# Two pairs of neighbouring norms computed from one variance each, and one ScalarE table set for all norms

**Profile.** How to read it: one execution, slowest core, us unless ns; L and a number is a source line. 1 busy time by engine, 2 the same in 40 slices (tenths; PEclk the granted TensorE clock), 3 DMA queues, 4 the chain that set the end, 5 groups by cost and what they waited for, 6 DMA issues and landing times. The chain is left out here.

```text
span 1816.8 us, 24123 instructions
## 1 busy us (share of the span) xinstructions
PE 1428.7 (79%) x8982; PEld 732.5 (40%) x8982; DVE 1020.0 (56%) x1809; ACT 695.4 (38%) x1194; POOL 576.5 (32%) x602
## 2 busy tenths in 40 slices
PE   6868755988968999699546995799999757689983
PEld 3345522433333444344223442444444332256542
DVE  3699746677642222577335673255556355478945
ACT  2344331666720000377213773133434321255420
POOL 1477704353312110331103211543331300146741
PEclk7789976789969999899667897799999969889985
DMA  3000010000020000100001001000000000000000
GB/s 99 0 1 0 1 43 1 1 1 1 1 74 0 0 0 0 49 1 1 9 0 48 1 1 43 1 1 2 2 1 2 2 26 1 6 1 2 2 3 23
DMA packets 17234, 20.57 MB, mean 11 GB/s; under 512 B 7819, under 2 KB 13179, under 8 KB 16488
## 3 DMA queue, kind: packets, MB, share of 16 engines
q1 hardware_dynamic: 17128, 19.13, 3.5%
HBM read 17.94 MB, written 1.05 MB: 10 GB/s over the span
## 5 line engine op out<-in xcount | busy, mean ns | idle before, releaser
L1697 DVE CUSTOM_DVE_ANT_0 P<-P,L2f_mask 128x128 f32<-128x128 f32 (+3 forms) x256 | 118.4, 520 | 122.9 <-PE P L1602 122.9
L955 DVE TENSOR_REDUCE L0f_nm<-P 128x2 f32<-128x768 f32 (+3 forms) x88 | 97.4, 1119 | 53.7 <-PE P L862 53.6
L1820 PE MATMUL P<-L0m_hm,L0m_w 128*128 128x512 f32 x256 | 112.5, 599 | 2.7 <-POOL L0m_hm L1782 2.6
L1673 ACT ACTIVATE L2f_prob<-P 128x1024 f32<-128x1024 f32 x80 | 80.6, 1024 | 73.3 <-PE P L1614 73.3
L911 ACT ACTIVATE L0f_prob<-P 128x512 f32<-128x512 f32 x160 | 87.1, 605 | 36.9 <-PE P L873 35.5
L1533 POOL TENSOR_SCALAR_AFFINE_SELECT L2f_prob<-L2f_prob 128x512 f32<-128x512 f32 x64 | 39.8, 635 | 162.6 <-ACT L2f_prob L1673 162.6
L1602 PE MATMUL P<-L2f_ks,L2f_qs 48*128 48x512 f32 (+3 forms) x512 | 91.0, 467 | 0.3 <-DVE L2f_nm L1697 0.3
L1614 PE MATMUL P<-L2f_qs,L2f_ks 49*128 49x256 f32 (+3 forms) x512 | 84.5, 444 | 3.1 <-DVE L2f_nm L1697 2.3
L2123 POOL TENSOR_TENSOR L3x_exm<-L3x_exm,L3x_rec 128x2048 f32<-128x2048 f32 x16 | 72.3, 4529 | 22.7 <-DVE L3x_rec L2297 22.7
L1203 PE MATMUL P<-ident,L0x_pv 128*128 128x128 f32 x384 | 53.6, 304 | 29.0 <-POOL L0x_pv L1121 29.0
L1820 PEld LDWEIGHTS P<-L0m_hm,L0m_w 128*128 128x128 f32 x256 | 49.1, 192 | 65.0 <-issue 62.9
(11 more groups left out here) (584 smaller groups left out, 3344.2 us busy)
## 6 DMA issues: line engine op xcount, KB each, us to landing
L0m_w<-in_L0m_w SPq DMA_DIRECT2D x1, 2048.0 KB, 8.4
L0f_va<-in_L0f_va SPq DMA_DIRECT2D x3, 512.0 KB, 5.2
in_xt<-in_x SPq DMA_DIRECT2D x1, 1024.0 KB
L0x_segi<-in_segb SPq DMA_DIRECT2D x1, 1024.0 KB, 5.2
L0m_w<-in_L0m_w SPq DMA_DIRECT2D x1, 1024.0 KB, 10.3
out<-out_o SPq DMA_DIRECT2D x4, 256.0 KB, 2.5
L1x_va<-in_va SPq DMA_DIRECT2D x3, 256.0 KB, 3.1
L1x_vr<-in_vr SPq DMA_DIRECT2D x3, 256.0 KB, 4.0
```

Of the source, the lines that this page charges most:

```text
L955: nc.vector.tensor_reduce(S.nm[:, qt, first:first + 2 * many].rearrange("p (i e) -> p e i", e=2), P[:, bank:bank + 2, 0:many * width].rear ...
L1673: nc.scalar.activation(S.prob_of(b, g)[:, at:at + 2, :], P[:, bank:bank + 2, :], ACT.Exp).then_inc(*S.act_done.up())
L1697: m = nc.vector.tensor_tensor_reduce(out=at, in0=at, in1=mask[:, T - width:T], scale=1.0, scalar=-3.0e38, op0=ALU.add, op1=ALU.max, accum_ ...
L1820: m = mm(P[:, bank, :], lhs, hm[:, e, :], start=e == 0, stop=e == E - 1)
```

**Starting point.**

| what | value |
|---|---|
| time, median of 3 runs (range) | 1816.59 us (1812.44 to 1817.01) |
| profiled execution: own time, span | 1818.55 us, 1816.8 us |
| busy: PE, DVE, ACT, POOL | 79%, 56%, 38%, 32% |
| mean granted TensorE clock | 0.863 |
| ScalarE table loads, 1283 ns each | 12 at L225 (Ln), 12 at L228 (Exp), 1 at L148 |
| Tanh activations | 36 at L1844 (experts), 4 at L1979 (tree) |

**Computes.**

```python
def _layernorm(x, axis=-1, eps=1e-05):
    m = jnp.mean(x, axis=axis, keepdims=True)
    v = jnp.var(x, axis=axis, keepdims=True)
    return (x - m) / jnp.sqrt(v + eps)

x = x + _L0_ffn_ref(_layernorm(x), ...)   # _attn begins with _layernorm(x, ln1_w, ln1_b), eps 1e-5
x = x + _L2_ffn_ref(_layernorm(x), ...)   # begins with _rmsnorm(x, w_ln1), eps 1e-5
```

**Change tried.** The norm pairs `n0f` + `n0a` and `n2f` + `n2a` become one phase each, `phase_norm_twice`. The centred x has a mean of zero, so the second norm's variance is v / (v + eps), and its factor times the first one is 1 / sqrt(v (1 + eps) + eps^2). ScalarE takes both factors from the variance, two Ln and two Exp per batch in turn; VectorE writes the second norm (`dst2`) and GpSimd the first (`dst`). Every norm phase begins with a preload of one table set for ScalarE; that call is also new in `phase_norm`. The eps tile now holds EPS and EPS squared.

```diff
         @block.scalar
         def _(act):
+            nc.scalar.preload_act_table_set("natural_log_exp_and_others")
 
             for b in range(NB):
                 act.wait_ge(*var_up.at(0, b + 1))
...
+def phase_norm_twice(nc, G, name, src, dst, dst2, gain, bias, fetch, sq, sq2):
+    ph = Phase(nc, name)
+    P = G["P"]
+    step, ld = ph.count("step"), ph.count("ld")
+    given = [v for v in (gain, bias) if v is not None]
+    cols = [ph.sb(f"col{n}", [128, 1]) for n in range(len(given))]
+    gain, bias = ([c[:, 0:1] for c in cols] + [None, None])[:2]
+    mean_up, cent, squared, squared_by_dve, var_up, ln, ln2, rstd, rstd2, scaled, out, out2 = (
+        ph.count(n) for n in ("mean_up", "cent", "squared", "squared_by_dve", "var_up", "ln", "ln2", "rstd", "rstd2", "scaled", "out", "out2"))
+    with nc.Block() as block:
+        @block.sync
+        def _(sp):
+            load_all(sp, ld, [(c[:], v) for c, v in zip(cols, given)])
+            load_all(sp, *fetch)
+        @block.tensor
+        def _(pe):
+            for b in range(NB):
+                nc.tensor.matmul(P[:, b, :], G["mean"][:], src[:, b, :], start=True, stop=True).then_inc(*mean_up.up())
+            for b in range(NB):
+                pe.wait_ge(*(squared_by_dve if b % 2 else squared).at(0, b // 2 + 1))
+                nc.tensor.matmul(P[:, 4 + b, :], G["mean"][:], sq[:, b, :], start=True, stop=True).then_inc(*var_up.up())
+        @block.vector
+        def _(dve):
+            for b in range(NB):
+                dve.wait_ge(*mean_up.at(0, b + 1))
+                nc.vector.tensor_tensor(dst[:, b, :], src[:, b, :], P[:, b, :], ALU.subtract).then_inc(*cent.up())
+                if b % 2:
+                    dve.wait_ge(*cent.at(0, b + 1))
+                    nc.vector.tensor_tensor(sq[:, b, :], dst[:, b, :], dst[:, b, :], ALU.mult).then_inc(*squared_by_dve.up())
+            dve.wait_ge(*ld.at(0, 16 * len(given)))
+            for b in range(NB):
+                dve.wait_ge(*rstd2.at(0, b + 1))
+                dve.wait_ge(*cent.at(0, b + 1))
+                nc.vector.scalar_tensor_tensor(out=dst2[:, b, :], in0=dst[:, b, :], scalar=gain, in1=sq2[:, b, :],
+                                               op0=ALU.mult, op1=ALU.mult).then_inc(*scaled.up())
+                if bias is not None:
+                    dve.wait_ge(*scaled.at(0, b + 1))
+                    nc.vector.tensor_scalar(dst2[:, b, :], dst2[:, b, :], bias, None, ALU.add).then_inc(*out2.up())
+            dve.wait_ge(*scaled.at(0, NB))
+            if bias is not None:
+                dve.wait_ge(*out2.at(0, NB))
+        @block.gpsimd
+        def _(pool):
+            for b in range(0, NB, 2):
+                pool.wait_ge(*cent.at(0, b + 1))
+                nc.gpsimd.tensor_tensor(sq[:, b, :], dst[:, b, :], dst[:, b, :], ALU.mult).then_inc(*squared.up())
+            for b in range(NB):
+                pool.wait_ge(*rstd.at(0, b + 1))
+                pool.wait_ge(*scaled.at(0, b + 1))
+                nc.gpsimd.tensor_tensor(dst[:, b, :], dst[:, b, :], sq[:, b, :], ALU.mult).then_inc(*out.up())
+            pool.wait_ge(*out.at(0, NB))
+        @block.scalar
+        def _(act):
+            nc.scalar.preload_act_table_set("natural_log_exp_and_others")
+            for b in range(NB):
+                act.wait_ge(*var_up.at(0, b + 1))
+                nc.scalar.activation(sq2[:, b, :], P[:, 4 + b, :], ACT.Ln, bias=G["eps"][:, 1:2], scale=1.0 + EPS).then_inc(*ln2.up())
+                nc.scalar.activation(sq[:, b, :], P[:, 4 + b, :], ACT.Ln, bias=G["eps"][:, 0:1]).then_inc(*ln.up())
+                act.wait_ge(*ln2.at(0, b + 1))
+                nc.scalar.activation(sq2[:, b, :], sq2[:, b, :], ACT.Exp, scale=-0.5).then_inc(*rstd2.up())
+                act.wait_ge(*ln.at(0, b + 1))
+                nc.scalar.activation(sq[:, b, :], sq[:, b, :], ACT.Exp, scale=-0.5).then_inc(*rstd.up())
+    ph.done()
...
-    norm((ld, loads), sq=S.prob[0][:, 0:NB, :])
+    norm((ld, loads), sq=S.prob[0][:, 0:NB, :], sq2=S.prob[1][:, 0:NB, :])
...
-        phase_norm(nc, G, "n0f", X, Y)
-        phase_conv_attention(nc, G, D, lambda fetch, sq: phase_norm(nc, G, "n0a", Y, Z, gain=D["L0_ln1_w"], bias=D["L0_ln1_b"], fetch=fetch, sq=sq))
+        phase_conv_attention(nc, G, D, lambda fetch, sq, sq2: phase_norm_twice(nc, G, "n0a", X, Y, Z, D["L0_ln1_w"], D["L0_ln1_b"], fetch, sq, sq2))
...
-        phase_norm(nc, G, "n2f", X, Y)
-        phase_latent_heads(nc, G, D, lambda fetch, sq: phase_norm(nc, G, "n2a", Y, Z, center=False, gain=D["L2_w_ln1"], fetch=fetch, sq=sq))
+        phase_latent_heads(nc, G, D, lambda fetch, sq, sq2: phase_norm_twice(nc, G, "n2a", X, Y, Z, D["L2_w_ln1"], None, fetch, sq, sq2))
...
-    d["eps"] = np.full((128, 2), EPS, f32)
+    d["eps"] = np.broadcast_to(np.array([EPS, EPS * EPS], f32), (128, 2))
```

**Predicted.** The prediction took a serial chain to bound the kernel at both sites, each norm running alone between two barriers. Its terms, 15.3 + 10.2 + 10.3 - 2 = 33.8 us saved, gave 1783 us, between 1775 and 1793.

**After the run.** New time over old: 0.9841, so faster.

| what | before | after |
|---|---|---|
| median, us (range) | 1815.8 (1812.44 to 1817.01) | 1786.33 (1782.72 to 1790.46) |
| profiled execution: own time, span | 1818.55, 1816.8 | 1782.72, 1781.0 |
| ScalarE table loads | 25 | 23 |
| mean granted TensorE clock | 0.863 | 0.861 |

Each median is of four executions. The ratio is 0.9841, with a 95% interval of 0.9811 to 0.9872. Nine executions of the changed kernel, these four and five of a later session, have a median of 1783.25 us.

What follows compares the result with a forecast made beforehand.

Steps and rivals of the forecast that it cites:

- Merging the first pair saves 15.3 us: First pair of norms: 32.4 us becomes 17.1 (4.6 to first Ln, 9.9 for Ln and Exp, 2.6 behind), saving 15.3 us.
- Merging the second saves 10.2 us: Second pair of norms: 30.0 us becomes 7.3 + 9.9 + 2.6 = 19.8, saving 10.2 us.
- The other eight norms lose 1283 ns each, 10.3 us: Eight unmerged norms: the unhidden table load between Ln and Exp, 1283 ns each, goes away, saving 10.3 us.
- Tanh's new loads cost 2 us: Two expert phases and tree: Tanh must load its table, three to twelve loads, mostly during waits for TensorE; 2 us charged.
- The attentions keep their work, and the clock may shift a few microseconds: Attention stages: Exp keeps its work and order, no change expected, though the granted clock may shift a few microseconds.
- The strongest way to slower: all 40 Tanh activations reload in the open, 1832 us: Expert phases and tree: every Tanh reloads a table unhidden, 40 x 1.28 = 51 us, ending at 1832; slower given 0.02.

**Why the prediction came out as it did.**

The main cause of the gain is the shorter serial chain of the norms. The two merged norm phases take 16.6 and 18.5 us where the pairs took 32.4 and 30.0, 27.2 us less. In the other eight norms the table load between the last Ln and the first Exp is gone, and the step from one to the other fell from 2.00 us to 0.58. Over two profiles of either kernel, pairs and single norms went from 144.3 to 108.3 us on average, 36.0 less (single norms counted to their first Exp), and the spans from 1814.8 to 1780.1, 34.7 less; all else together grew by 1.3 us. The medians were 1815.8 and 1786.3 us, and 1816.5 and 1780.8 us in a second session; the forecast was 1783, between 1775 and 1793. Both medians lie in that range. The terms of the sum were off by 0.5 to 2 us each, in both directions, so that the total came this close is partly luck.

- *Merging the first pair saves 15.3 us.* It saved 15.75. Two terms missed and cancelled in part: ScalarE's sixteen functions were charged with 9.9 us, from the 0.69 us listed for one Ln, and took 8.9, since neighbours overlap and start 0.52 to 0.58 us apart; behind the last Exp 3.1 us passed, not 2.6, as GpSimd's last multiply waits for VectorE's and then takes 1.50 us.
- *Merging the second saves 10.2 us.* It saved 11.4: the same overcharge, here with 2.6 us behind the last Exp, and a first Ln that came 7.0 us in and not 7.3.
- *The other eight norms lose 1283 ns each, 10.3 us.* The switch measured 1.42 us, the load and the overlap lost across it, which makes 11.3 us for eight. The eight norms, from start to first Exp, fell by 9.0 all the same, from 82.1 to 73.1 us on average over two profiles each. In two of them the saving was given back ahead of it: the norm before the second cross attention reached its first Ln after 6.00 us for 4.60, at a granted TensorE clock of 0.76 for 1.00, and the norm before the second expert phase after 3.2 us for 2.3, at 0.50 for 1.00. With the shared set alone, and no norms merged, the kernel took 1799.1 us for 1817.0, 17.8 us less for twelve norms, with an interval of 15.6 to 22.7.
- *Tanh's new loads cost 2 us.* This step missed. There were twelve, the upper count, and none cost anything: the shortest wait for TensorE behind one of them was 1.68 us. With the set loaded once a phase, 3 loads for 12, the kernel took 1781.5 us against 1780.8 for the change run again, and the three phases took the same time to 0.1 us in those two profiles.
- *The attentions keep their work, and the clock may shift a few microseconds.* The stages outside the norms, whose instructions hardly differ, summed to 1652.6 to 1665.0 us over eight profiles, so their sum did shift by a few microseconds. From the kernel before to the change it grew by 1, which is shifts that cancel (averages of two profiles each): the attention behind the first pair went from 241.0 to 237.5 us, the first cross attention from 131.8 to 134.4, the second from 136.6 to 132.1 (in the first profile of each, the granted clock there was 0.85 and 0.89), the latent attention from 317.8 to 320.6, the last layer's attention from 180.1 to 184.8. The sum of the forecast had nothing for all of this, and that it adds up to about nothing is luck. Two profiles of the kernel before agree in every such stage within 0.7 us, those of the change differ by 3.8 in the first cross attention. So a part of these shifts goes with the edit and a part with the execution; how the edit makes its part was not tried. One part of it went with the merge: the latent attention behind the second pair took 317.8 to 318.1 us in the three profiles with separate norms and 319.1 to 320.6 in the five with merged ones.
- *The strongest way to slower: all 40 Tanh activations reload in the open, 1832 us.* The loads came once a loop pass, twelve times, and ahead of the wait, not behind it.

The two parts of the change do not simply add. The merge without the shared set, with all Ln ahead of all Exp, gained 10.6 us by the median (about 16 in five executions, about 4 in the other five), and 18.4 in the merged norms of its profile; with the functions left in the order of the change but without the preloads, both switches of each batch stood in the open, a batch took 5.04 us for 2.19, and the whole gained 9.4. One table set is what lets Ln and Exp alternate batch by batch, and so lets the two multiplies, which hinder each other, run beneath ScalarE.

Open is why the merge without the shared set, profiled in an execution of 1810.5 us, lost 10.4 us again: 1.8 in the heads of the single norms and 8.6 outside, of which the first cross attention has 5.0. Its ten executions lay around 1801 us at a mean granted clock of 0.860 and from 1810 to 1816 at 0.854 to 0.857, so the clock goes with it; what pushes one execution to either side was not tried.

**What to carry to other kernels.**

Between barriers, where a phase's stages run one after another, price a merge by the stages that vanish, and charge the busiest engine the distance between starts of its instructions, not their listed times. Look for a table set that holds all functions that alternate in the hot chain: its worth was 1.4 us at each switch on the chain. A table load cost nothing where the engine went on to wait for another, here 1.68 us or more behind the load, as it is issued ahead of the wait: count exposed loads, not loads. And leave room for shifts of TensorE's clock in the other stages: here single stages went up to 5 us either way, more than some terms of the forecast.

**What the runs showed of the hardware.**

- The switch of table sets cost 1.42 us of chain time, 1.28 of it the load.
- VectorE's multiply of two operands from on-chip memory took 0.75 us alone and 1.75 us when begun under GpSimd's multiply of 1.50 us. GpSimd's took 1.26 us in the second merged norm of the changed kernel, where VectorE does nothing beside it.
- TensorE came out of a merged norm at the lower level of its clock and stayed there longer. Ahead of the latent attention it had been idle for 6.49 us in the kernel before, and for 9.00 us in the changed one; over the last 6 us of the norm phase the granted clock was 0.67 and 0.50, the latter being the level of 1.2 GHz. The windows view of these 6 us, and below it of that attention's stretch from 14 to 30 us, each of the kernel before and then of the change:

```profile
1127.55:1133.55 6.00, 0.00 (x0) 0.00 (x0) 2.74 (x4) 3.74 (x6) 0.00 (x1) 0.67 0.46 124
```

```profile
1088.88:1094.88 6.00, 0.00 (x0) 0.00 (x0) 1.50 (x2) 3.37 (x7) 3.20 (x4) 0.50 0.00 0
```


```profile
1147.55:1163.55 16.00, 4.95 (x16) 2.61 (x14) 0.79 (x2) 3.24 (x4) 13.38 (x15) 0.79 0.00 0
```

```profile
1108.88:1124.88 16.00, 6.92 (x17) 3.69 (x17) 0.79 (x2) 3.46 (x5) 11.66 (x13) 0.71 0.00 0
```

  In the later stretch the granted clock is 0.79 and 0.71, and the same 16 or 17 matmuls are busy for 4.95 and 6.92 us. In all three profiles with separate norms the clock there was 0.79 or 0.80, in all five with merged ones 0.71. What was saved in the norm is given back in a small part behind it, 1.2 us by the first transpose of the attention's output (83.7 us into the stage before, 84.9 after).
